# Moving the clears of batch 1 to POOL and batch 1's centring two steps earlier in an attention and FFN kernel

### What is the reference?

```
def attn(x):                                   # 512 tokens, D = 128, 16 heads of 8
    q, k, v = split_heads(x @ qkv_w.T + qkv_b)
    q, k = rope(q), rope(k)                    # q * cos + rotate_half(q) * sin
    p = softmax(where(causal, -inf, q @ k.T * 8 ** -0.5))
    return merge_heads(p @ v) @ proj_w.T + proj_b
def ffn(x):                                    # ternary weights, hidden 512, a scale per output
    h = silu(tlin(x, w1)) * tlin(x, w2)
    return tlin(gelu(tlin(gelu(tlin(h, h1)), h2)), w3)
x = x + layernorm(attn(layernorm(x)))          # x: 16 x 512 x 128, float32
x = x + layernorm(ffn(layernorm(x)))
```

### What does the change do?

The bias of the projection comes by one DMA of 192 KB, already spread over 128 partitions, where a DMA of one row, a matmul by ones and a ScalarE copy made it. ScalarE's clears of batch 1's values (two halves) and of the third key slot become two memsets on POOL right after batch 0's reciprocal root. POOL centres batch 1's x ahead of two low parts, not behind them. `xn1` goes from step 6 to 4, the `qkv1{t}` from steps 7 to 10 to steps 6, 8, 11 and 12, `k1` from 4 to 5, `q1` from 5 to 7, the turning's high part of group 2 from 4 to 5. DVE's low parts of batch 1 come two steps later. Four of the eight sums move, the flag matmul too. The opening matmuls of ones are 10, not 6, and the turns that keep PE busy ahead of step 0 are 5, not 8.

```
-FLAG_STEP = 80
+FLAG_STEP = 86
-LOW_SUMS = (13, 20, 42, 47, 53, 58, 64, 69)
+LOW_SUMS = (11, 12, 20, 47, 53, 58, 64, 82)
-XN1_STEP, QKV1_STEPS = 6, (7, 8, 9, 10)
-HIGH0_STEPS = {2: 4, 3: 10}
-CLEAR_STEP = 11
+XN1_STEP, QKV1_STEPS = 4, (6, 8, 11, 12)
+HIGH0_STEPS = {2: 5, 3: 10}
+LOW_BEHIND = 2
-    put(4, "k1")
+    put(5, "k1")
-        put(STEPS * u - (4 if u > 1 else 6), f"q{u}")
+        put(STEPS * u - 4, f"q{u}")
-WARM_FIRST = 6
+WARM_FIRST = 10
-WARM_LAST = 8
+WARM_LAST = 5
...
# SyncE
-            sp.dma_start(bias_row, qkv_b).then_inc(bias_in, 16)
-                    sp.wait_ge(alone_cleared, u)
+                    sp.wait_ge((alone_cleared, last_cleared)[u - 1], 1)
# POOL
-            pool.wait_ge(consts_in, 16)
+            nc.gpsimd.memset(v_sb[:, 1], 0.0).then_inc(v_cleared, 1)
+            nc.gpsimd.memset(alone_all[:, (KRING - 1) * PER * TOKENS:].bitcast(F32), 0.0).then_inc(last_cleared, 1)
+            pool.wait_ge(v_cleared, 1)
+            nc.gpsimd.memset(ones_col[:, 1], 1.0).then_inc(consts_made, 1)
+            pool.wait_ge(consts_in, 16 * 2)
             pool.wait_ge(rope_dve, 8)
             rope_group(1)
             rope_group(2)
-            low_rest(1, 1)
-            low_rest(0, 1)
             ...
             nc.gpsimd.tensor_tensor(xn[:], x_sb[:, 1], meanvar[:, :, 0:1].to_broadcast([P, TILES, D]),
                                     ALU.subtract).then_inc(ln_done, 1)
+            low_rest(1, 1)
+            low_rest(0, 1)
...
# PE
-                if kind == "bias":
-                    pe.wait_ge(bias_in, 16)
-                    nc.tensor.matmul(bank[:, 0:3 * D], all_ones[0:1, :], bias_row, start=True,
-                                     stop=True).then_inc(f_full[b], 1)
# ScalarE
-            act.dma_start(ropes[:].rearrange("p t c -> p (t c)"), rope).then_inc(consts_in, 16)
+            for dst, src in ((ropes[:].rearrange("p t c -> p (t c)"), rope), (qkvb[:], qkv_b)):
+                act.dma_start(dst, src).then_inc(consts_in, 16)
-            clear_v(slice(0, half))
-            act.wait_ge(f_full[f_bank("bias")], f_uses("bias"))
-            nc.scalar.activation(qkvb[:], banks[:, F_BANKS[f_bank("bias")], 0:3 * D],
-                                 ACT.Copy).then_inc(f_empty[f_bank("bias")], 1)
...
-            clear_keys(1)
+            nc.scalar.activation(alone_all[:, PER * TOKENS:2 * PER * TOKENS],
+                                 later[:, 0:1].to_broadcast([P, PER * TOKENS]), ACT.Copy).then_inc(alone_cleared, 1)
...
-                if n == 0:
-                    clear_v(slice(half, TILES))
...
-                if s == CLEAR_STEP:
-                    clear_keys(2)
# DVE
-            dve.wait_ge(f_empty[f_bank("bias")], f_uses("bias"))
-            dve.wait_ge(consts_in, 16)
+            dve.wait_ge(consts_in, 16 * 2)
...
-                    if s in steps:
-                        low_tile(i, steps.index(s))
+                    if s - LOW_BEHIND in steps:
+                        low_tile(i, steps.index(s - LOW_BEHIND))
```

More of the change, by code:

```diff
@@ L62 @@
 EARLY_BANKS = {"qkv00": BANK_E, "qkv01": BANK_E + 1, "qkv02": BANK_E + 2, "q0": BANK_S, "k0": BANK_S + 1,
-               "copy0": BANK_E, "xm0": BANK_S, "bias": BANK_S + 1, "xn1": BANK_E, "qkv10": BANK_E + 1, "qkv11": BANK_E + 2, "qkv12": BANK_E,
+               "copy0": BANK_E, "xm0": BANK_S, "xn1": BANK_E, "qkv10": BANK_E + 1, "qkv11": BANK_E + 2, "qkv12": BANK_E,
                "qkv13": BANK_E + 1}
@@ L114, in side_work @@
 def side_work():
-    at = {-1: ["bias", "xn0", "xm0"] + [f"qkv0{t}" for t in range(TILES)] + ["q0", "k0", "copy0"]}
+    at = {-1: ["xn0", "xm0"] + [f"qkv0{t}" for t in range(TILES)] + ["q0", "k0", "copy0"]}
     def put(step, name):
         at.setdefault(step, []).append(name)
-    put(4, "k1")
+    put(5, "k1")
     for u in range(UNITS):
@@ L230, in build @@
         qk = (qk0[:], work[:, 8 * TOKENS:].rearrange("p (t a d) -> p t a d", t=TILES, a=2))
-        bias_row = work[0:1, 6 * TOKENS:6 * TOKENS + 3 * D]
         any_lo = sb("any_lo", [P, 2 * W_PIECES])
@@ L254, in build @@
         wqkv_in = sem("wqkv_in")
-        bias_in = sem("bias_in")
         consts_in = sem("consts_in")
@@ L262, in build @@
         k_half = sem("k_half")
+        last_cleared = sem("last_cleared")
         proj_in = sem("proj_in")
@@ L501, in _ @@
             low_rest(0, 2)
-            pool.wait_ge(v_cleared, 2)
-            nc.gpsimd.memset(ones_col[:, 1], 1.0).then_inc(consts_made, 1)
-            pool.wait_ge(f_empty[f_bank("bias")], f_uses("bias"))
             for t in range(TILES):
@@ L593, in side @@
                     pe.wait_ge(f_empty[b], f_uses(name, 0))
-                if kind == "bias":
-                    pe.wait_ge(bias_in, 16)
-                    nc.tensor.matmul(bank[:, 0:3 * D], all_ones[0:1, :], bias_row, start=True,
-                                     stop=True).then_inc(f_full[b], 1)
-                elif name in ("xn0", "xm0"):
+                if name in ("xn0", "xm0"):
                     for t in range(TILES // 2):
@@ L1019, in leave @@
                     if t == 0:
-                        act.wait_ge(v_cleared, 2)
+                        act.wait_ge(v_cleared, 1)
                         act.wait_ge(ln_rstd, NORMS.index("in1") + 1)
@@ L1538 @@
         "proj_w": proj_rows.reshape(D, D),
-        "qkv_b": np.asarray(L0_attn_qkv_b)[None, :],
+        "qkv_b": rows(L0_attn_qkv_b),
         "proj_b": rows(L0_attn_proj_b),
```

### Where does the old version spend its time?

How to read it: one execution, slowest core, us unless ns; L and a number is a source line. 1 busy time by engine, 2 the same in 40 slices (tenths; PEclk the granted TensorE clock), 3 DMA queues, 4 the chain that set the end, 5 groups by cost and what they waited for, 6 DMA issues and landing times.

```text
span 165.5 us, 2893 instructions; the slowest of 8 cores (163.9 to 165.5 us)
## 1 busy us (share of the span) xinstructions
PE 147.1 (89%) x900; PEld 102.7 (62%) x900; DVE 123.5 (75%) x468; ACT 117.9 (71%) x244; POOL 77.1 (47%) x119
## 2 busy tenths in 40 slices
PE   7998984899889999999999997999999999999920
PEld 6477652785555676675574653475588767788910
DVE  5477979477997898897867977749569539467872
ACT  4757869678869989889797476585555497874810
POOL 7408996697970514233053953517662470302020
PEclk9999999659999999999999999999999999999996
DMA  4798020200207152523320000000000000000102
GB/s 124 215 298 281 5 69 0 63 2 0 63 4 207 33 178 63 169 54 80 116 63 2 4 0 0 0 0 4 0 0 0 0 0 4 0 2 0 63 4 67
DMA packets 4242, 9.26 MB, mean 56 GB/s; under 512 B 897, under 2 KB 2178, under 8 KB 4226
## 3 DMA queue, kind: packets, MB, share of 16 engines
q1 hardware_dynamic: 3218, 5.78, 12.3%
q0 software_dynamic: 576, 2.88, 5.6%
q10 hardware_dynamic: 432, 0.39, 0.9%
HBM read 6.69 MB, written 0.52 MB: 44 GB/s over the span
## 4 chain that ended last, share of the span: by engine, by line
PE 57%; DVE 16%; ACT 11%; issue 8%; POOL 4%; POOLq 1%; DVEq 0%; ACTq 0%
PE banks L681 11%; PE banks L719 8%; PE banks L697 8%; PE banks L752 7%; PE banks L753 6%; PE banks L581 5%; DVE banks L1266 5%; PE banks L617 3%; DVE work L1323 2%; PE banks L569 2%; DVE work L1320 2%; PE banks L575 1%; DVE qrows_all L1328 1%; POOL rstd L403 1%; ACT work L983 1%
## 5 line engine op out<-in xcount | busy, mean ns | idle before, releaser
L1266 DVE CUSTOM_DVE_ANT_0 banks<-banks,later 128x128 f32<-128x128 f32 (+3 forms) x128 | 59.5, 515 | 11.1 <-PE banks L681 10.7
L924 ACT ACTIVATE probs<-banks 128x512 f32<-128x512 f32 (+1 forms) x88 | 45.8, 561 | 6.9 <-PE banks L697 6.5
L681 PE MATMUL banks<-alone_all,qT_all 128*128 128x512 f32 (+1 forms) x88 | 40.6, 465 | 2.2 <-DVE rowmax L1266 1.9
L526 POOL TENSOR_SCALAR_AFFINE_SELECT probs<-probs 128x512 f32<-128x512 f32 x32 | 20.2, 637 | 36.9 <-ACT probs L924 36.8
L697 PE MATMUL banks<-qT_exp,alone_all 128*128 128x128 f32 (+3 forms) x128 | 35.6, 338 | 0.9 <-issue 0.7
L681 PEld LDWEIGHTS banks<-alone_all,qT_all 128*128 128x128 f32 x88 | 17.5, 200 | 18.5 <-DVE rowmax L1266 12.1
L697 PEld LDWEIGHTS banks<-qT_exp,alone_all 128*128 128x128 f32 x128 | 23.6, 202 | 4.4 <-issue 1.9
L719 PE MATMUL banks<-probs,v_sb 128*32 128x128 f32 (+3 forms) x256 | 22.2, 441 | 0.7 <-DVE o_tok L1294 0.4
L1266 DVE DVE_READ_ACCUMULATOR2_ANT rowmax<- 128x1 f32 x128 | 17.7, 138 | 0.0
L403 POOL TENSOR_TENSOR rstd<-veps,neg_half 128x4 f32<-128x4 f32 x6 | 6.5, 1078 | 22.0 <-DVE veps L1189 22.0
L753 PE MATMUL banks<-alone_all,w_hi 128*128 128x512 f32 (+1 forms) x48 | 16.3, 354 | 0.0
(11 more groups left out here) (145 smaller groups left out, 276.6 us busy)
## 6 DMA issues: line engine op xcount, KB each, us to landing
ffn_f<-ffn_w SPq DMA_DIRECT2D x4, 704.0 KB, 8.5
w_hi<-ffn_w POOLq DMA_DIRECT2D x4, 704.0 KB, 5.1
alone_all<-kT_flat SPq DMA_DIRECT2D x28, 64.0 KB, 2.0
out<-x_sb SPq DMA_DIRECT2D x4, 128.0 KB, 2.0
x_sb<-x SPq DMA_DIRECT2D x1, 256.0 KB, 3.0
wqkv<-qkv_w ACTq DMA_DIRECT2D x1, 192.0 KB, 2.9
x_sb<-x ACTq DMA_DIRECT2D x1, 128.0 KB, 2.2
x_sb<-x SPq DMA_DIRECT2D x1, 128.0 KB, 2.9
```

The costliest lines, as they stand in the source:

```text
L526: nc.gpsimd.affine_select(out=diag, in_=diag, compare_op=ALU.is_ge, fill=0.0, base=0, pattern=[[0, PER], [1, P]], channel_multiplier=-1).t ...
L681: nc.tensor.matmul(banks[:, BANK_S + n % SRING, 0:len(heads) * nk], qT_max[:, u % 2, qt * P:nk], kT[:, u % KRING, heads[0]:heads[-1] + 1, ...
L924: nc.scalar.activation(probs[:, kt, heads[0]:heads[-1] + 1, 0:nq], banks[:, BANK_E + n % ERING, 0:len(heads) * nq].rearrange("p (h n) -> p ...
L1266: last = nc.vector.tensor_tensor_reduce(score, score, later[:, (TILES - 1 - qt) * P:], 1.0, MASKED, ALU.add, ALU.max, rowmax[:, b, qt, hea ...
```

### How long did it take before?

| | us |
|---|---|
| median of 3 runs | 168.1 (167.64 to 168.59) |
| the profiled execution's own time | 167.44 |
| its span, slowest core | 165.5 |
| spans of the 8 cores | 163.9 to 165.5 |
| busy PE / DVE / ACT / POOL | 147.1 / 123.5 / 117.9 / 77.1 |

### Faster or slower?

The kernel now needs 2.8% more time.

The kernel became slower. The ratio of its time to the kernel before is 1.0283, with a 95% interval of 1.0239 to 1.0326: 168.1 us before, 171.89, 172.1 and 173.87 us after.

What follows compares the result with a forecast made beforehand. The prediction took a filled PE pipeline with one 2.83 us hole, then 6.82 us at clock 0.52, as the bound. 0.7 + 1.0 + 0.3 - 0.2 (longer opening, bias load) = 1.8 us, so 166.3 us, range 164.5 to 168.3.

Steps and rivals of the forecast that it cites:

- the later low parts: DVE's low parts two steps later: perhaps 0.3 us gained.
- The opening was taken as neutral: Opening without the bias matmul, with four more matmuls of ones: 0 within 0.3 us, as PE waits for centred x anyway.
- 0.7 us at the first exponent matmul: First exponent matmul, at 30.80 us before, expected 0.7 us earlier (0 to 2) with the clear on POOL.
- a clock that stays up behind it: The 6.82 us stretch at clock 0.52: stays up in perhaps six of ten cases, at most 1.7 us, 1.0 expected.
- the earlier input of batch 1: Batch 1's input arriving earlier: another 0.2 us named as gain, not in the written sum.
- That won time stays won: Later slices have PE nine tenths busy or more, so time won early should largely stay won.
- The strongest way to the other side: ScalarE loaded in steps 11 and 12, exponents no earlier, clock falls again, rotation delayed by 0.3 us: 168.4 us.

### Why was the prediction wrong?

The forecast was 166.3 us and faster; the kernel took a ratio of 1.0283 to the one before, some 172 us.

**The main cause.** The changed kernel has DVE write the low parts of batch 1's keys two steps later. A low part is what is left over when ScalarE has written the rotated keys in the matmul's rounded type, and PE needs all of them before it can turn the keys. The last of them then stands in step 34, the very step in which PE turns the keys of unit 4. PE gets there three banks ahead of DVE, and waits while DVE splits the maxima and takes six row maxima first: 3.3 to 3.5 us, where it had waited 0.3 to 0.7. With that wait the granted clock falls to half, for 3.4 to 6.8 us. With the low parts alone put back to their old steps, the changed kernel took 168.34 us and not 172; with the low parts alone moved two steps later, the kernel before took 171.42 us and not 167.77. With the table load (below) already out of the way, putting them back brought 170.12 us down to 165.88. So they cost 2.0 to 2.7% of the time, 3.4 to 4.5 us.

**The step that failed first.** The prediction priced the later low parts as a gain of perhaps 0.3 us on DVE, without a reason. It didn't ask who waits for the low part. The chain of waits of the kernel before had the low part of the keys directly ahead of PE's turning of unit 4's keys, with 0.3 us of wait on the slowest core and 0.7 on the others: there was no slack to move it by two steps. In place of a gain of 0.3 us, the runs showed a loss of 3.4 to 4.5.

**The second step that failed.** The opening was taken as neutral within 0.3 us, since PE would wait for the centred x anyway, and stood in the sum with a loss of 0.2. It left out that the moved clear was also ScalarE's first instruction, and so the one that brought its table load of 1.28 us ahead of need. With the clear on POOL, the load stood between the turned x and the projection; PE waited 1.4 us more, and two of the profiled cores 2 to 5 had half clock for 3.4 us right after, so that their first row maxima came at 17.1 to 17.2 us and not at 15.6 to 16.0. One tiny early copy on ScalarE gave back 1.3%, some 2 us (172 us to 170.12). The Trainium skill, "ScalarE: Activation LUTs", section "What ACT_TABLE_LOAD costs", gives about 1283 ns for the load itself, and this trace has the same 1.28 us. It adds a drain of about 1380 ns; here the copy behind the early load, on a ScalarE that was idle before it, started 0.02 us after its end, so this trace doesn't show one.

**The step that held, and its size.** Apart from the low parts and the opening, the prediction's sum of 1.8 us had 0.7 us at the first exponent matmul and 1.0 us from a clock that stays up behind it, 1.7 us together. (It leaves out the 0.2 us that the prediction names for the earlier input of batch 1.) With both faults taken out the kernel was 1.16% faster than before, 1.95 us. That the figures are so close is in part luck, as some of the gain lies elsewhere. From the first exponents to unit 3's keys it was 4.6 us on all eight cores and not 5.8 to 6.9, which is 1.2 us or more for the term of 1.0. The first exponents came at 28.3, 28.4 and 29.5 us on the three cores without a lower clock ahead of them and at 29.7 to 31.2 us on the five others, where seven of eight had them at 30.6 to 30.9 before. On the slowest core, which sets the time, they came at 31.15 us, no earlier than before. The opening gave what the prediction had denied it: the first row maxima came at 14.3 to 14.9 us on all cores and not at 15.6 to 16.0 on seven of eight, for the projection's weight loads took 0.19 us each (median) on all cores and up to 0.34 us on those seven. That this is due to the ten matmuls of ones or to ScalarE's lighter opening was not tried apart.

**A third cost, not tried apart.** In the kernel before no core waits for the DMA that brings the keys of unit 1. In the changed kernel cores 2 to 5 all do, for 1.8 to 2.9 us, and with both faults out all eight still do, for 1.6 to 2.6 us, with half clock behind it on five of them. The prediction has no term for it. PE now reaches the first bank of unit 1 sooner (on core 2 of the changed kernel 7.3 us behind its first bank of row maxima, where the slowest core took 9.3 before), and the turning of these keys, moved from step 4 to step 5, starts 3.8 us behind that first bank and not 3.0. No run put that step back alone, so what it would give is open; from these rows we estimate that 0.8 us of the wait is its part.

**That won time stays won** held too: from unit 4's keys to the last FFN matmul it is 108.6 us before, and 108.7 us with both faults out. The same holds for lost time: what is lost ahead of 60 us shows in full at the end. The prediction argued this from later slices with PE nine tenths busy or more, which is not quite what the page shows: the two slices from 41 to 50 us have eight tenths, and there PE waits for row maxima and for the low part.

**The strongest way to the other side**, as forecast, was a ScalarE too full in steps 11 and 12, a clock that falls again, and a bias load or a busier POOL that delays the rotation, 168.4 us. ScalarE was not too full: the hole there shrank from 2.83 to 0.6 and 0.9 us. The clock did fall near the first exponents on three of the profiled cores 2 to 5; the longest wait of PE ahead of it was the one for unit 1's keys, 2.1 to 2.9 us there, but what made it fall was not tried apart. The loss came from two small parts of the change that the sum had down as a gain of 0.3 us and as nearly free.

### What carries over to other kernels?

Before an operation is moved to a later step, look at who waits for it, not at what its own engine gains: if the consumer waits for it already, if only 0.3 us, every operation that is now ahead of it on its engine is added to the consumer's wait. When the first work of ScalarE is moved to another engine, see where the table load then falls, and keep some tiny activation early. A wait of about 3 us on PE should be priced with the slower clock behind it: with the low parts alone moved in the kernel before, PE came to the awaited keys some 2 us later, and the unit behind took another 1.3 to 2.5 us more.

### What did the runs show of the hardware?

The granted clock in the rows doesn't tell of the opening. The profile has PEclk at 1.00 from 0 to 12 us in the kernel before, yet on its slowest core most weight loads of the projection took 0.34 us each up to 9.4 us, and 0.19 us at 24.82 us, for the same operation and tile. In the stretch from 29.53 to 36.35 us, where the column reads 0.52, a weight load of the same shape takes 0.33 us. So the opening had the pace of the lower level under a column that says the upper.

```profile
7.52 0.34 PEld L617 LDWEIGHTS banks<-wqkv,xnT 128*128 128x128 f32 x1 [0.30 <-issue]
...
24.82 0.19 PEld L617 LDWEIGHTS banks<-wqkv,xnT 128*128 128x128 f32 x1
...
31.61 0.33 PEld L681 LDWEIGHTS banks<-alone_all,qT_all 128*128 128x128 f32 x1
```

It was so on seven of the eight cores. On core 6 all eight of these loads took 0.19 us, and its first row maxima came at 14.49 us where the others had theirs at 15.6 to 16.0.

Cores with the same program and nearly the same waits differ in whether and for how long the clock falls. With the wait of 3.3 to 3.5 us it stayed low for 3.4 us on two of the profiled cores 2 to 5 of the changed kernel and for 6.8 us on the two others. Of the 8 cores of the kernel with both faults taken out, three never fell ahead of 150 us, one of them with a wait of 2.4 us, while another fell behind one of 2.1 us. So the slowest core, not the typical one, is what a short wait is paid on.
